# Two dense phases of a graph network in pairs of units, with the centring product in four quadrants

**Trace summary.** The page is one execution under the profiler, slowest core; times in us unless marked ns, Lnnn a source line. Parts: engine busy times, 40 slices in busy tenths (PEclk is TensorE's granted clock), DMA queues, the critical chain, the costliest instruction groups (busy, mean ns, idle before and its releaser), DMA issues.

```text
span 3241.1 us, 34298 instructions
## 1 busy us (share of the span) xinstructions
PE 2530.7 (78%) x9768; PEld 1159.6 (36%) x9768; DVE 2332.6 (72%) x4033; ACT 2006.2 (62%) x3995; POOL 2023.8 (62%) x2069
## 2 busy tenths in 40 slices
PE   5999999968788759999998988772777770396563
PEld 2333333346433223333333753331333330263321
DVE  6888888779866427777776778763999990497552
ACT  3888888855454437887786545442888880373331
POOL 6777774045277767777760005776777567794776
PEclk9999999989898869999998989885999995698786
DMA  2444444255322125666663543221777773463321
GB/s 71 139 137 137 136 137 123 84 160 172 123 80 69 46 80 184 188 181 184 188 184 125 181 142 112 91 77 60 227 226 227 225 215 89 117 199 121 98 94 43
DMA packets 249717, 443.45 MB, mean 137 GB/s; under 512 B 53221, under 2 KB 59711, under 8 KB 249529
## 3 DMA queue, kind: packets, MB, share of 16 engines
q1 hardware_dynamic: 191512, 384.36, 35.8%
q0 software_dynamic: 58016, 56.92, 8.8%
HBM read 274.00 MB, written 169.78 MB: 137 GB/s over the span
## 4 chain that ended last, share of the span: by engine, by line
PE 44%; DVE 18%; issue 17%; POOL 16%; DMA 2%; ACT 1%; SPq 1%; POOLq 1%; DVEq 0%; ACTq 0%
PE banks L1301 7%; PE banks L1309 7%; PE banks L1315 7%; PE banks L1324 6%; PE banks L1320 5%; PE banks L1277 5%; POOL x L631 5%; POOL out_dram L631 4%; POOL normed L631 4%; DVE st L994 3%; POOL GB L620 3%; PE banks L1332 3%; DVE st L1009 2%; DVE N L1018 2%; DVE NT L1037 2%
## 5 line engine op out<-in xcount | busy, mean ns | idle before, releaser
L1277 PE MATMUL banks<-ident,N 128*128 128x128 f32 x2076 | 319.9, 284 | 330.7 <-POOL N L651 144.5
L620 POOL DMA_INDIRECT GB<-x,gidx x400 | 381.4, 953 | 169.5 <-issue 118.5
L620 POOL DMA_INDIRECT GB<-normed,gidx x400 | 402.5, 1006 | 131.0 <-issue 121.8
L1277 PEld LDWEIGHTS banks<-ident,N 128*128 128x128 f32 x2076 | 244.3, 144 | 635.4 <-issue 376.3
L620 POOL DMA_INDIRECT GB<-in_x_dram,gidx x400 | 388.1, 970 | 132.3 <-issue 132.3
L712 ACT ACTIVATE SQ<-banks,vec 128x512 f32<-128x512 f32 x369 | 251.9, 683 | 332.3 <-PE banks L1304 215.2
L1309 PE MATMUL banks<-SQ,mean 128*128 128x512 f32 x738 | 423.8, 657 | 10.7 <-ACT SQ L712 10.7
L1301 PE MATMUL banks<-HT,center 128*128 128x512 f32 x492 | 293.8, 681 | 140.8 <-DVE HT L1026 134.2
L1058 DVE TENSOR_TENSOR N<-banks,st 128x512 f32<-128x512 f32 x246 | 169.7, 690 | 275.0 <-ACT st L708 203.4
L724 ACT ACTIVATE HID<-banks,vec 128x512 f32<-128x512 f32 x492 | 309.4, 679 | 56.4 <-PE banks L1315 56.4
L994 DVE TENSOR_REDUCE st<-X 128x8 f32<-128x512 f32 (+1 forms) x246 | 192.8, 784 | 150.2 <-DMA X<-ends 120.2
(11 more groups left out here) (157 smaller groups left out, 4753.0 us busy)
## 6 DMA issues: line engine op xcount, KB each, us to landing
X<-in_x_dram SPq DMA_DIRECT2D x194, 256.0 KB, 2.7
X<-x SPq DMA_DIRECT2D x194, 256.0 KB, 2.7
ends<-GB SPq DMA_DIRECT2D x75, 512.0 KB, 4.1
X<-ends SPq DMA_DIRECT2D x50, 512.0 KB, 4.1
normed<-N SPq DMA_DIRECT2D x97, 256.0 KB, 2.0
N<-normed SPq DMA_DIRECT2D x97, 256.0 KB
x<-OUT SPq DMA_DIRECT2D x97, 256.0 KB, 2.2
out_dram<-OUT SPq DMA_DIRECT2D x97, 256.0 KB, 3.2
```

The costliest lines, as they stand in the source:

```text
L620: pool.indirect_dma_start(out=GB[:, slot, g, :], out_offset=None, in_=table[l][:, :], in_offset=bass.IndirectOffsetOnAxis(ap=gidx[:, u, g: ...
L1277: ins = pe.transpose(to[:, 128 * j:128 * j + 128], rows[:, h, g0 + 2 * j:g0 + 2 * j + 2, :].rearrange("p g d -> p (g d)"), ident[:, :])
```

**Old kernel.**

- time, median of three: 3239.14 us (3237.21 to 3243.93)
- the profiled execution: 3242.97 us, span 3241.1 us
- TensorE busy: 2530.7 us (78%)
- VectorE busy: 2332.6 us (72%)
- ScalarE busy: 2006.2 us (62%)
- GpSimd busy: 2023.8 us (62%)
- chain that ended last: TensorE 44%, VectorE 18%, issue 17%, GpSimd 16%
- granted TensorE clock, 80 to 640 us: 1.00
- granted TensorE clock, 1200 to 1760 us: 1.00

**Task.**

```python
def block(x, graph):                       # x: 100000 nodes x 64, float32
    h = relu(layernorm(x))
    return x + graph(h)

x = x + L0(relu(layernorm(x)))             # L0: two layers, each over 25000 edges
x = x + L1(relu(layernorm(x)))             # L1: one layer

def L0_layer(h):                           # what a node without an incoming edge needs:
    h1 = layer_norm(h + bo) * g1 + b1      # attention adds wV/Z @ wo for nodes with edges
    ffn = relu(h1 @ w1 + c1) @ w2 + c2     # 64 -> 128 -> 64
    return layer_norm(h1 + ffn) * g2 + b2
```

**Patch.** The dense phases of layers 0 and 1 walk 49 pairs of units instead of 98 units. A pair is 2,048 nodes, 16 rows in a partition, and loads, stores, sums, centring, squares and the first norm of the raw rows take a pair at a time. The two units of a pair are the even and the odd rows of a partition (`half(pair, k)`); behind the first norm the work goes on by units. The centring product of a pair is four products of 64x64, one for each quadrant of the array, where there were two of 128x128. The order of the work in each engine is written anew (`pairs_`). All transposes of these phases now use one bank of PSUM and all variance products another. In the second phase SyncE issues, in a step, the residual rows of the next pair, then the rows of the third next, then the store of this one. The steps at which gathered groups are stored are spaced anew. Cut to its core:

```diff
+PAIRS = UNITS // 2
+PAIRED = [("dense", 0), ("dense", 1)]
+def half(pair, k):
+    return Unit(2 * pair.n + k)
-        LG1 = sb("LG1", [128, 512])
+        LG1 = sb("LG1", [128, 2, 512])
-        N2 = sb("N2", [128, 2, GP, D])
+        N2 = sb("N2", [128, 2, 2 * GP, D])          # OUT and X2 likewise
+        def mine(buf, ph, u):
+            if ph in PAIRED:
+                return buf[:, u.turn % 2, :, :].rearrange("p (g a) d -> p a g d", a=2)[:, u.slot, :, :]
+            return buf[:, u.slot, 0:GP, :]
...
-                first, each = (5, 3.4) if l < 2 else (7, 5.6)
+                first, each = (2, 1.9) if l < 2 else (6, 4.5)
...
+                def pairs_(at):                      # SyncE
+                    if ph in RAW:
+                        for m in at(5):
+                            load_x(ph, m)
+                    else:
+                        for m in at(1):
+                            load_r(ph, m)
+                        for m in at(3):
+                            load_n(ph, m)
+                    for m in at(0):
+                        store_rows(ph, m)
...
+                def pairs_(at):                      # TensorE
+                    for m in at(0):
+                        hidden(ph, half(m, 1))
+                    for m in at(1):
+                        pair_centred(ph, m)
+                    for m in at(0):
+                        to_rows(ph, half(m, 0))
+                    for m in at(2):
+                        pair_in(ph, m, 0)
+                    for m in at(1):
+                        variance(ph, half(m, 0))
+                    for m in at(0):
+                        net_out(ph, half(m, 1))
+                    for m in at(1):
+                        variance(ph, half(m, 1))
+                        hidden(ph, half(m, 0))
+                    for m in at(0):
+                        to_rows(ph, half(m, 1))
+                    for m in at(2):
+                        pair_in(ph, m, 1)
+                    for m in at(1):
+                        net_out(ph, half(m, 0))
...
+            def pair_in(ph, m, s):
+                if s == 0:
+                    w(pe, (x_normed if ph in RAW else rows_loaded).done(ph, m))
+                else:
+                    w(pe, turned_rows_kept.done(ph, half(m, 0)))
+                for j in range(4):
+                    g = 2 * j + s
+                    ins = pe.transpose(psT[1][:, 128 * j:128 * j + 128],
+                                       N0[:, m.slot, 2 * g:2 * g + 2, :].rearrange("p a d -> p (a d)"), ident[:, :])
+                ins.then_inc(rows_turned.sem, 1)
+
+            def pair_centred(ph, m):
+                w(pe, turned_rows_kept.done(ph, half(m, 1)))
+                for s in range(2):
+                    for r in range(2):
+                        p, c = slice(64 * r, 64 * r + 64), slice(64 * s, 64 * s + 64)
+                        ins = pe.matmul(psC[r][c, :], (center_in if ph[1] == 1 else center)[p, p],
+                                        HT[p, m.slot, s, :, :].rearrange("p j n -> p (j n)"), start=True, stop=True)
+                ins.then_inc(centred_ready.sem, 1)
```

More of the change, by code:

```diff
@@ L28 @@
 TAIL = (N - (UNITS - 1) * ROWS) // GP
+PAIRS = UNITS // 2
+PAIR_TAIL = (N - (PAIRS - 1) * 2 * ROWS) // (2 * GP)
 EP, ET = 125, 200
@@ L38, with groups, __init__ @@
 RAW = [(k, l) for k, l in PHASES if l != 1 and k != "fix"]
+PAIRED = [("dense", 0), ("dense", 1)]
+AHEAD = 4
 def units(phase):
     return UNITS if phase[0] == "dense" else EUNITS
+def groups(phase):
+    return PAIRS if phase in PAIRED else units(phase)
 class Count:
-    def __init__(self, sem, phases):
-        self.sem, self.base, at = sem, {}, 2
+    def __init__(self, sem, phases, size):
+        self.sem, self.base, at = sem, {}, AHEAD
         for ph in PHASES:
             self.base[ph] = at
-            at += units(ph) if ph in phases else 0
+            at += size(ph) if ph in phases else 0
     def done(self, ph, u):
@@ L62, with __init__ @@
 class Slots:
-    def __init__(self, sems, phases):
+    def __init__(self, sems, phases, size):
         self.sems, self.base, at = sems, {}, [0, 0]
@@ L69, in __init__ @@
             if ph in phases:
-                at = [at[h] + 16 * ((units(ph) + 1 - h) // 2) for h in range(2)]
+                at = [at[h] + 16 * ((size(ph) + 1 - h) // 2) for h in range(2)]
     def done(self, ph, u):
@@ L187, in build @@
         shift_row = sb("shift_row", [128, D])
-        OUT = sb("OUT", [128, 2, GP, D])
-        X2 = sb("X2", [128, 2, GP, D])
+        OUT = sb("OUT", [128, 2, 2 * GP, D])
+        X2 = sb("X2", [128, 2, 2 * GP, D])
         EA = sb("EA", [128, 2, GP, D])
@@ L234, in build, with count @@
         owner = {"dve": [], "act": [], "pe": [], "pool": []}
-        def count(eng, name, phases):
-            c = Count(sem(name), phases)
+        def count(eng, name, phases, size=units):
+            c = Count(sem(name), phases, size)
             owner[eng].append(c)
             return c
[L241 to L247, removed]
+        x_summed = count("dve", "x_summed", RAW, groups)
+        x_centred = count("dve", "x_centred", RAW, groups)
+        x_squared = count("act", "x_squared", RAW, groups)
+        x_squares_summed = count("dve", "x_squares_summed", RAW, groups)
+        x_variance_logged = count("act", "x_variance_logged", RAW, groups)
+        x_rstd_ready = count("act", "x_rstd_ready", RAW, groups)
+        x_normed = count("dve", "x_normed", RAW, groups)
         rows_turned = count("pe", "rows_turned", UPD)
         turned_rows_kept = count("dve", "turned_rows_kept", UPD)
-        centred_ready = count("pe", "centred_ready", UPD)
+        centred_ready = count("pe", "centred_ready", UPD, groups)
         centred_squared = count("act", "centred_squared", UPD)
@@ L295, in build, with slots @@
         sums_ready = count("dve", "sums_ready", EDGE)
[L297 to L302, removed]
+        def slots(name, phases, size=units):
+            return Slots([sem(f"{name}{h}") for h in range(2)], phases, size)
+        x_loaded = slots("x_loaded", RAW, groups)
+        rows_loaded = slots("rows_loaded", [p for p in PHASES if p not in RAW], groups)
+        residual_loaded = slots("residual_loaded", BACK, groups)
         edge_rows_loaded = slots("edge_rows_loaded", EDGE[:2])
         sums_loaded = slots("sums_loaded", FIX)
-        rows_stored = slots("rows_stored", DENSE)
+        rows_stored = slots("rows_stored", DENSE, groups)
         targets_stored_in = [EDGE[0], EDGE[2]]
@@ L329, in leaving, with width @@
             return OUT if ph in BACK else N2
+        def width(ph):
+            return 2 * GP if ph in PAIRED else GP
+        def mine(buf, ph, u):
+            if ph in PAIRED:
+                return buf[:, u.turn % 2, :, :].rearrange("p (g a) d -> p a g d", a=2)[:, u.slot, :, :]
+            return buf[:, u.slot, 0:GP, :]
         def barrier(eng, ph):
@@ L338, in gather_slot @@
             return u % GSLOTS, u // GSLOTS + l * ((EUNITS - 1 - u % GSLOTS) // GSLOTS + 1)
-        wide = {ph: (2 if ph[0] == "edge" else 1) * GP for ph in PHASES}
+        wide = {ph: (2 if ph[0] == "edge" or ph in PAIRED else 1) * GP for ph in PHASES}
         def w(eng, what):
@@ L393, in node_rows, with pair_rows, group_rows @@
                 return t[bass.ds(n * ROWS + parts.start * GP, m * GP), :].rearrange("(p g) d -> p g d", g=GP)
+            def pair_rows(t, pair):
+                m = PAIR_TAIL if pair == PAIRS - 1 else 128
+                return t[bass.ds(pair * 2 * ROWS, m * 2 * GP), :].rearrange("(p g) d -> p g d", g=2 * GP)
+            def group_rows(t, ph, u):
+                return pair_rows(t, u.n) if ph in PAIRED else node_rows(t, u.n, part(ph, u))
             def part(ph, u):
+                if ph in PAIRED:
+                    return slice(0, PAIR_TAIL if u.n == PAIRS - 1 else 128)
                 return slice(0, TAIL if ph[0] == "dense" and isinstance(u.n, int) and u.n == UNITS - 1 else 128)
@@ L410, in load_x @@
                 w(sp, x_centred.before(ph, u))
-                if ph[0] == "dense":
+                if ph in PAIRED:
+                    sp.dma_start(X[p, h, :, :], pair_rows(table[ph[1]], u.n)).then_inc(x_loaded.sems[h], 16)
+                elif ph[0] == "dense":
                     sp.dma_start(X[p, h, 0:GP, :], node_rows(table[ph[1]], u.n, p)).then_inc(x_loaded.sems[h], 16)
@@ L419, in load_n @@
                     return
-                p, h = part(ph, u), u.slot
+                h = u.slot
+                if ph in PAIRED:
+                    w(sp, rows_turned.before(ph, half(u, 1), 4))
+                    sp.dma_start(N0[part(ph, u), h, :, :], pair_rows(normed1, u.n)).then_inc(rows_loaded.sems[h], 16)
+                    return
                 w(sp, (ends_in_psum if ph[0] == "edge" else rows_turned).before(ph, u))
-                if ph[0] == "dense":
```

(134 more changed lines are left out.)

11 lines of the change are left out of this document (6 added, 5 removed).

**After the run.** The kernel now needs 3.8% less time.

The changed kernel takes 3118.0 us, median of four (3116.33 to 3123.0), against 3241.53 us, median of four (3237.21 to 3247.63); the ratio is 0.962 (0.9599 to 0.9641).

A forecast was written before the change was run, and what follows sets the result against it. TensorE was taken to set the pace in both paired dense phases; 94 + 5 - 20 - 5 = 74 us less gave 3165 us, range 3135 to 3205, with faster at 0.83, within 0.2% at 0.05, slower at 0.12.

The forecast's parts named there:

- the sum: Both paired dense phases: 94 us for centring plus 5 for raw rows, less 20 for fills and 5 for waits, leaves 74 us.
- the gathers: Second dense phase: 400 gathers of 1.33 us take 533 us, close to its new length, so no more can be won.
- The pace of a pair: Both paired dense phases: TensorE sets the pace; a pair costs 12.34 and 11.82 us before and loses 0.96 us.
- The quadrants: Centring in both paired phases: one full product of 0.96 us less for each pair, 47 us a phase, 94 in all.
- the step at risk: Centring: four quadrants run at once; with no overlap near 3430 us, by two only near 3245 us; slower given 0.12.
- The raw rows of the first phase: First dense phase: norms of raw rows cost fewer operations, so part of 0.25 us a unit goes, counted as 5 us.
- Ends of the phases: Both paired phases: longer fills, as four stages ahead of the net are of pairs; 10 us a phase, 20 lost.
- New waits: Rewritten order of the paired phases: new waits, with less slack for ScalarE, cost 5 us.

**Why the prediction was wrong.**

The kernel gained 123.5 us where 74 were forecast. The direction and the main mechanism were right; a gain in another phase was left out, and terms were mis-sized against each other.

**What failed: the sum stopped at the two paired phases.** The forecast took the change to act there alone, and weighed the gathers only against the length of the second dense phase. The diff also spaces the stores of the gathered groups of the third layer anew (first step 6, then every 4.5 units, in place of 7 and 5.6), a term that the sum put at nothing without a reason, and it is worth 41 us. In the third layer the units ended at 2683 us, but the edge phase had to wait until 2794 us for the gathers. These had stood still for 41.7 us, because SyncE stored a group every 24.3 us while gathering one took 20.0. With only that line put into the kernel before, it took 3204.1 us against 3243.7 us, and the layer's dense and edge phases fell from 699.6 to 659.4 us; with only that line put back in the changed kernel it took 3160.9 us. Had the term been in the sum, it would have come to about 115 us, near the measured 123.5.

**The pace of a pair: right in kind, TensorE sets it.** A pair (two units, 2,048 nodes) went from 12.33 us in the first and 11.83 us in the second dense phase to 10.99 us in both. With their edge phases layers 0 and 1 lost 55.4 and 27.9 us, 83 against the 74 forecast for them. That these two numbers lie so close is in part luck, as the next terms show: one was too large, one too small.

**The quadrants: too large.** 94 us were counted, 0.96 us for each of 98 pairs, for four 64x64 centring products that hold TensorE as long as one full product. With two full products in their place, in a kernel that leaves the rows of a partition in another order but does the same amount of work elsewhere, a pair took 11.75 us: 0.76 us a pair, 74 us. The kernel took 3190.1 us, ratio 0.983 to before against 0.962, which makes 69 us. Two full products in succession hold TensorE for 1.82 us, not twice 0.96, and four quadrants for 1.02. That the four run at once was the step at risk, read off two half-array products, and it held. The Trainium skill, "TensorEngine Tiling (Array Packing)", section "The Solution", lists 64x64 as four independent tiles; the trace agrees, with eight instructions in 1.02 us.

**The raw rows of the first phase: too small.** A unit of the first phase, which norms raw rows, took 0.25 us more than one of the second, 25 us over 98 units, and only 5 us were counted as going away. With full products, a pair still fell from 12.33 to 11.75 us there, 28 us over 49 pairs, and the first phase became as fast as the second. Merged operations and the new order of the engines did that together; which of them was not separated.

**Ends of the phases: about right in size, partly another cause.** 20 us were counted for longer fills. In the traces the first product of the hidden layer comes 6.2 and 0.6 us later after the phase's first gather, and from the last one to the first of the edge phase it takes 8.4 and 9.5 us more, together 25 us. About 10 us of it is no fill: the last pair has 106 partitions, and its transfers ran on two of the sixteen DMA engines. With those transfers cut into 10 and 96 partitions the two gaps ahead of the edge phases were 4.8 and 5.0 us shorter, a wait of the last pair on its rows was gone (5.7 us), and the kernel took 3106.7 us, 12 less. The Trainium skill, "DMA: Bandwidth & Descriptors", section "Why a DMA increments its semaphore by 16 and not by 1", says that a transfer uses the largest number of engines up to 16 that divides the slowest dimension of its source and of its destination, which for 106 is 2; the trace agrees, with a DMA share of 0.13 while that load alone ran.

**New waits: 5 us counted, none seen in the steady pace, and that hung on one order.** The pace of a pair is steady in both phases up to the last pair. But with the residual rows asked for a pair later, behind the store, as the kernel before did, the changed kernel took 3241.9 us and lost everything: each pair then waited on its residual rows and took 13.52 us in the mean. The forecast named this order nowhere; it was worth 121 us, as much as the whole gain.

So the measured outcome has two causes. In the paired phases TensorE, which sets the pace, does less for a pair (74 us by the quadrants and 32 by pairs and their order, less some 25 us at the ends and 6 on the last rows), provided that SyncE asks for residual rows first; and in the third layer gathers no longer wait for full slots (41 us). That layer still ends on its gathers: its units end at 2600 us, its edge phase begins at 2671 us.

**What to carry to other kernels.**

Read a diff for every phase that a changed constant reaches, and follow the wait that ends each phase: a helper that stores too seldom (every 24.3 us, where a group was gathered in 20.0) can hold the next phase, while the main work is long done. When units are merged, "one unit ahead" becomes a different distance: work out anew, from the issue of a load to its first use, whether it still arrives in time. And look at the ragged last block, since its partition count can decide how many DMA engines it gets: two of sixteen for 106 partitions here.

**What was not expected of the hardware.**

A load of 424 KB over 106 partitions took 13.6 us from issue to use, four of them (1636 to 1640 us) with 0.13 of the DMA engines and 55 GB/s, where loads of 512 KB over 128 partitions landed in a median of 6.8 us. Four 64x64 products cost 1.02 us where one full product cost 0.96. In the first phase a gather took 1067 ns in the mean after the change and 970 before, though the same rows are gathered; with two full centring products in a pair, and so a pair every 11.75 us instead of 10.99, it took 1005 ns, so that merged operations and larger transfers, which that kernel has too, are not the whole of it. That phase didn't end on the gathers, and the cause stays open.
